# Ten late recurrent outputs move into the query bank of the next attention, and its keys and values spread over two recurrent steps

## The chip, the core and the metric

The kernel runs on one NeuronCore of one Trainium2 chip. The five engines (PE for matmuls and transposes, DVE, ACT, POOL, and SP, which here only issues DMAs) each work through their own instructions in order and wait on semaphores for one another. The metric is the device time of the whole kernel in microseconds, smaller is better, as the median of the runs shown.

## What is computed

Two decoder layers on x of shape (2, 1024, 256), 16 tiles of 128 rows. A layer is attention, cross attention over 154 context rows, and a feed-forward block, each added to x. Only the first two blocks of the second layer are touched: a gated linear recurrence with quantised weights and activations, and a narrow cross attention of 16 heads of 16 columns. `LN` is a layer norm without weights; the query scale of 1/4 is folded into `wq` and `bq`.

```
# recurrence
i, f, g = bitlinear(x, w_i), sigmoid(bitlinear(x, w_f)), bitlinear(x, w_g)
h_t = f_t * h_(t-1) + (1 - f_t) * i_t            # a scan over rows
o   = rmsnorm(h) * g * sigmoid(g)
x   = x + bitlinear(o, w_o)                      # rounds to 8 bits, product, rescale
# narrow cross attention
q, k, v = LN(x) @ Wq + bq, ctx @ Wk + bk, ctx @ Wv + bv
x   = x + softmax(q k^T / 4) v @ Wo + bo
```

## The kernel before

The kernel is written engine by engine: in a block each engine has a function that issues its instructions in a fixed order, and semaphores (`wait`, `at`) tie them together. Two blocks matter.

**The recurrence** (`recurrent`, from 808 us). Its main loop runs over steps k = 0 to 28 on all engines. In step k tile k is multiplied with the three weights (products on PE in `products`, an eviction with rounding on ACT in `evict`), its gates are computed (`forget`, `sig_g` on ACT, `gate`, `new` on DVE, `keep` on POOL), and with a lag of one to three steps it is turned (`scan_turn`), scanned on DVE, turned back (`turn_back`), multiplied with the gate (`u`) and normalised (`zo` on POOL). The tile's output o = k - 13 (`LAG = 13`) is rounded on POOL, turned on PE, evicted on ACT, multiplied with `w_o` on PE and added to x on DVE, with the statistics for the next layer norm (`rowstat`). After tiles 8 and 16 `out_scales` computes the scales of eight outputs at once. Thus steps 0 to 15 carry tiles, 16 to 18 drain them, and 19 to 28 carry outputs only.

An object `nx` of class `CrossNarrow` puts the attention's preparation into the same loop: keys, values and the remainder rows of the values (26 of 154 rows of context lie past the first 128) before step 1, the halves of the weights `wo` and `wq` in steps 15 to 17, and the queries of tile group 0 in steps 18 to 24. The keys are written as a high and a low part in fp32r, as are x and the queries (`kth`/`ktl`, `xh`/`xl`, `qh`/`ql`).

**The attention** (`CrossNarrow.run`, from 917 us). Tiles t = 0 to 15 in pairs, a group g = t // 2. For a group: `normal` (layer norm of a tile into `xn`, on DVE), `turn_x` (PE), `high_x` (ACT), `low_x` (DVE), `queries` (12 products on PE), `high_q` (ACT), `low_q` (DVE), then 12 copies by DMA on SP's queue that lay the heads out (`query_copies`, into `qd`, two buffers). All of a group's turns and products go through one PSUM bank, `Q_BANK`, so groups take turns in it. For a tile: six blocks of `scores` on PE through three banks, each followed by `highest` (the maximum, DVE) and `exp` (ACT); five `turn`s of the probabilities with copies on ACT and DVE; `weigh` with the values; `raw`, `back`, `normalise`, `again`, `high_o`, `low_o`, `output`, `add`. POOL adds the bias to x and gathers the remainder columns (`gather`).

The order of these on each engine is not written out by hand. `order()` is a list planner: each item has an engine, an estimated span and the items it follows; at each turn it takes the item that can start first, plus a hold that some kinds carry (`held`: `high_x` 0.45, `queries` and `high_q` 0.3). The first score of a group follows ("laid", g), an item of 7.5 on SP for the copies. What the planner fixes, the engines then do in that order, whatever the real times are.

## Time and profile before

| | us |
|---|---|
| median of 3 runs (1425.85 to 1431.0) | 1428.05 |
| the profiled execution, own time | 1432.4 |
| its span, first to last instruction | 1430.7 |
| recurrence, 808.2 to 917.2 | 109.0 |
| attention, first score (917.3) to last tile's output (about 1068) | some 151 |

The mean granted clock of TensorE is 0.946 of 2.4 GHz over the whole span. The rows further down are from the trace of that execution: a timeline row gives the start, the duration of a merged group of like instructions, the engine, the line of the kernel, the operation, what it writes and reads with shapes, how many there are, and in brackets how long the engine stood idle before and what released it.

### The profile page before, as it was taken

The page shows a single profiled execution, that of the slowest core. Times are in us where ns is not written, and L with a number is a line of the kernel's source. Part 1 is how long each engine was busy: PE and PEld are TensorE (multiplying, and loading weights), DVE is VectorE, ACT ScalarE, POOL GpSimd, SP SyncE. Part 2 cuts the span into 40 slices and gives each one's busy share as a digit, 9 for nine tenths or more (in the row PEclk, how much of TensorE's full clock was granted, in tenths as well). Part 3 has the DMA queues.
Part 4 walks back from the last instruction along what each step waited for, and adds up shares of the span by engine and source line. Part 5 has one row for each costly group of instructions (what it writes and reads, how often), then busy time and mean ns, then how long its engine had stood idle before and what let it go on. Part 6 is the DMA issues. An engine that isn't in the chain of part 4 may idle for free. (4 is left out here: it accounts for less than half of the span.)

```text
span 1430.7 us, 27678 instructions
## 1 busy us (share of the span) xinstructions
PE 1296.7 (91%) x9691; PEld 1037.2 (72%) x9691; DVE 1010.1 (71%) x2014; ACT 882.9 (62%) x2215; POOL 457.0 (32%) x628
## 2 busy tenths in 40 slices
PE   4979999999699999989999866689988699999997
PEld 3534444436599999977888654578877699999995
DVE  4687878734566665556788687578875688888773
ACT  4427666774476666645121467478873688888883
POOL 5311222218444333326000356311100244444430
PEclk8979999999899999999999987599998799999998
DMA  4655422200000000003000210022203577777755
GB/s 91 189 122 138 68 46 47 47 1 5 30 2 2 1 2 1 2 6 121 1 0 1 75 24 1 23 62 47 51 10 107 187 232 232 232 233 233 230 158 188
DMA packets 97916, 116.15 MB, mean 81 GB/s; under 512 B 23549, under 2 KB 83187, under 8 KB 97779
## 3 DMA queue, kind: packets, MB, share of 16 engines
q1 hardware_dynamic: 88323, 99.83, 25.7%
q0 software_dynamic: 4416, 12.06, 2.6%
q10 hardware_dynamic: 5040, 2.49, 0.7%
q8 instruction: 78, 1.28, 0.4%
q14 instruction: 59, 0.48, 0.1%
HBM read 88.47 MB, written 16.55 MB: 73 GB/s over the span
## 5 line engine op out<-in xcount | busy, mean ns | idle before, releaser
L827 ACT ACTIVATE sa_probs<-ps 128x512 f32<-128x512 f32 (+1 forms) x304 | 154.5, 577 | 87.6 <-PE ps L780 86.4
L851 DVE TENSOR_REDUCE sa_top<-ps 128x2 f32<-128x1024 f32 (+3 forms) x160 | 171.8, 1114 | 40.9 <-PE ps L756 25.5
L2738 PE MATMUL ps<-me_h,me_w_parts 128*128 128x256 f32 x1104 | 140.9, 288 | 4.8 <-issue 2.9
L2738 PEld LDWEIGHTS ps<-me_h,me_w_parts 128*128 128x128 f32 x1104 | 137.3, 193 | 6.4 <-issue 3.1
L2752 PE MATMUL ps<-me_w_parts,me_mid 128*128 128x256 f32 x1104 | 136.3, 283 | 0.0
L2752 PEld LDWEIGHTS ps<-me_w_parts,me_mid 128*128 128x128 f32 x1104 | 132.4, 188 | 0.0
L3246 ACT ACTIVATE room<-ps,cx_top 128x154 f32<-128x154 f32 x256 | 96.6, 391 | 35.4 <-DVE cx_top L3295 34.9
L2819 DVE TENSOR_TENSOR me_w_parts<-me_chunk,me_w_parts 128x1024 fp32r<-128x1024 f32 x92 | 110.4, 1222 | 9.9 <-ACT me_w_parts L2779 8.3
L2803 ACT ACTIVATE me_full<-ps,me_b 128x256 f32<-128x256 f32 x184 | 95.2, 518 | 34.7 <-PE ps L2738 34.5
L2849 DVE TENSOR_TENSOR me_mid<-me_full,me_mid 128x256 fp32r<-128x256 f32 x184 | 89.9, 506 | 34.7 <-ACT me_mid L2805 34.6
L3125 POOL TENSOR_TENSOR room<-room 128x512 f32<-128x512 f32 x64 | 67.1, 1049 | 140.7 <-DVE room L3303 140.6
L753 PE MATMUL ps<-sa_k,sa_q 96*128 96x512 bf16 (+3 forms) x384 | 99.1, 342 | 4.8 <-DVE sa_top L851 3.3
L2697 POOL DMA_INDIRECT moe_results<-me_result,mp_target x46 | 53.0, 1151 | 155.5 <-DVE me_result L2837 149.1
L2779 ACT ACTIVATE me_w_parts<-me_chunk 128x1024 fp32r<-128x1024 f32 x92 | 100.1, 1148 | 0.0
L2805 ACT ACTIVATE me_mid<-ps,me_b 128x256 fp32r<-128x256 f32 x184 | 96.4, 524 | 0.0
L1498 PE MATMUL ps<-f_w_high,f_hid 128*128 128x512 f32 (+1 forms) x320 | 91.5, 371 | 2.0 <-DVE x L1660 2.0
L3295 DVE TENSOR_REDUCE cx_top<-ps 128x2 f32<-128x308 f32 x128 | 59.7, 470 | 46.7 <-PE ps L3165 46.0
L780 PE MATMUL ps<-sa_q,sa_k 99*128 99x512 bf16 (+3 forms) x384 | 89.4, 333 | 1.5 <-DMA sa_q<-sa_neg 0.9
L3910 ACT ACTIVATE cn_p<-ps,cn_top 128x154 f32<-128x154 f32 x256 | 79.1, 409 | 7.6 <-DVE cn_top L3964 7.4
L794 PE MATMUL ps<-sa_probs,v_all 128*32 128x512 f32 (+3 forms) x768 | 81.6, 498 | 1.8 <-ACT sa_o_raw L834 1.1
L753 PEld LDWEIGHTS ps<-sa_k,sa_q 96*128 96x128 bf16 x384 | 35.1, 100 | 62.8 <-DVE sa_top L851 32.5
L724 POOL TENSOR_SCALAR_AFFINE_SELECT sa_probs<-sa_probs 128x512 f32<-128x512 f32 x64 | 40.8, 637 | 103.2 <-ACT sa_probs L827 101.6
(466 smaller groups left out, 3370.5 us busy)
## 6 DMA issues: line engine op xcount, KB each, us to landing
me_chunk<-in_L_ffn_W_dram SPq DMA_DIRECT2D x92, 512.0 KB, 4.1
sa_k<-scr_k SPq DMA_DIRECT2D x48, 128.0 KB, 4.5
sa_q<-scr_q SPq DMA_DIRECT2D x96, 64.0 KB, 4.7
cn_qd<-cn_qh SPq DMA_DIRECT2D x60, 64.0 KB, 2.0
scr_q<-room SPq DMA_DIRECT2D x6, 512.0 KB, 5.6
scr_k<-room SPq DMA_DIRECT2D x6, 512.0 KB, 5.8
me_b<-in_L_ffn_b_dram SPq DMA_DIRECT2D x23, 128.0 KB, 3.6
x<-in_x_dram SPq DMA_DIRECT2D x4, 512.0 KB, 6.0
```

Source lines behind the costliest of these rows:

```text
L753: last = pe.matmul(out[:, a:a + w], self.q_st[0:96, slot, half, h0 + j, q0:q0 + P], self.k_st[0:96, slot, h0 + j, k0:k0 + w], start=True, ...
L827: act.activation(probs[:, step % self.PROBS, h0:h0 + many, 0:w], src[:, :, 0:w], ACT.Exp, scale=DH ** -0.5).then_inc(exped.sem, 1)
L851: dve.tensor_reduce(top2[:, k % 2, k0 // 512, h0:h0 + many, sb % HBLK], src[:, :, 0:w], AX.X, ALU.max).then_inc(freed.sem, 1)
L1498: last = pe.matmul(ps[:, O_BANK + n % RING, 0:w], hid[:, g % 2, net, m, part, cols], wt[:, m, w0:w0 + w], start=(i == 0), stop=(i == len(t ...
L2738: last = pe.matmul(ps[:, MID + n % 4, 0:RT], w[:, u % 2, 0, i, DM * k + P * b:DM * k + P * b + P], h[:, u % 2, j, k, :], start=(m == 0), s ...
L2752: last = pe.matmul(ps[:, OUT + n % 2, 0:D], mid[:, u % 2, b, i, P * a:P * a + P], w[:, u % 2, 1, j, D * b:D * b + D], start=(m == 0), stop ...
L2779: act.activation(part(n, 0), chunk[:, n % BUF, :], ACT.Copy).then_inc(w_high.sem, 1)
L2803: act.activation(full[:, n % 4, :], ps[:, MID + n % 4, 0:RT], ACT.Relu, bias=col).then_inc(s_full.sem, 1)
L2805: act.activation(mid[:, u % 2, b, 0, :], ps[:, MID + n % 4, 0:RT], ACT.Relu, bias=col).then_inc(high.sem, 1)
L2819: dve.tensor_tensor(part(n, 1), chunk[:, n % BUF, :], raw(part(n, 0)), ALU.subtract).then_inc(w_low.sem, 1)
L2849: dve.tensor_tensor(mid[:, u % 2, b, 1, :], full[:, n % 4, :], raw(mid[:, u % 2, b, 0, :]), ALU.subtract).then_inc(low.sem, 1)
L3246: last = act.activation(p[:, h + i, :], ps[:, S_BANK + n % SR, M * i:M * i + M], ACT.Exp, bias=top[:, t % 2, h + i:h + i + 1], accum_out=d ...
```

## The change

1. **Keys and values.** Only the first half of the keys stays ahead of step 0. The second half and the values go behind the products of step 0, the remainder rows of the values behind those of step 1. The keys' copies out of PSUM move from ACT to DVE, the remainder's copies too; the clears of `vm` and `vr` move from ACT to POOL. The waits on them move one step on. The weights' halves move from steps 15 to 17 to steps 2 to 4.
2. **The loop.** It has 22 steps instead of 29. Outputs 0 to 5 stay at steps 13 to 18. The queries of group 0 move from steps 18 to 24 to steps 16 to 19, for which tiles 0 and 1 alone are normalised; tiles 2 and 3, which POOL normalised here, are now normalised on DVE in the attention.
3. **Outputs 6 to 15** move into the attention, in three windows of `Q_BANK`: 6 to 9 behind group 1, 10 to 13 behind group 2, 14 and 15 behind group 3. Each is five items for the planner (`o_round` on POOL, `o_turn`, `o_evict`, `o_product`, `o_add`), and each waits for the `o_add` of the one before it. The next group's `turn_x` waits for the window's last `o_add`.
4. **Their layer norm.** For tiles 6 to 9 and 10 to 15 the reciprocal root is computed on POOL by an integer guess and Newton steps, 16 small operations in a row that each wait for the one before (`o_rstd`); `normal(6)` and `normal(10)` wait for it on DVE.

The diff, cut to what the next section speaks of:

```diff
 def recurrent(c, rec, nx):
-    STEPS = NT + LAG
+    STEPS = NT + 3
+    EARLY = STEPS - LAG
...
-                nx.tensor_keys(pe)
-                for k in range(STEPS):
+                nx.tensor_key(pe, 0)
+                for k in range(STEPS + nx.TAIL):
...
-                nx.scalar_keys(act)
-                nx.scalar_values(act)
...
 class CrossNarrow:
+    TAIL = 3
+    KEPT = NT - 10
+    WINDOWS = {1: range(6, 10), 2: range(10, 14), 3: range(14, 16)}
+    PARTS = ((6, 10), (10, 16))
...
     def tensor_step(self, pe, k):
         if k == 0:
+            self.tensor_key(pe, 1)
+            self.tensor_values(pe)
+        if k == 1:
...
-        if k == 21:
+        if k == 18:
             self.turn_x(pe, 0)
-        if k in (22, 23):
-            self.queries(pe, 0, k - 22)
+        if k == 19:
+            self.queries(pe, 0, 0)
+            self.queries(pe, 0, 1)
...
     def turn_x(self, pe, g):
         self.wait(pe, "xn", PAIR * g + PAIR)
         if g:
             self.wait(pe, "ql", g)
+        if g - 1 in self.WINDOWS:
+            self.wait(pe, "o_add", self.WINDOWS[g - 1][-1] + 1 - self.KEPT)
...
     def vector_step(self, dve, k):
+        if k == 0:
+            self.vector_key(dve, 1)
+        if k == 1:
+            self.vector_rest(dve)
...
+    def o_turn(self, pe, o):
+        n = o - self.KEPT
+        self.wait(pe, "o_round", n + 1)
+        for g, tiles in self.WINDOWS.items():
+            if o == tiles[0]:
+                self.wait(pe, "ql", g + 1)
+        if n:
+            self.wait(pe, "o_add", n)
+        for d in range(KD):
+            last = pe.transpose(self.c.ps[:, self.Q_BANK, P * d:P * d + P], self.zo[:, o, P * d:P * d + P], self.c.ident[:, :])
...
+    def o_add(self, dve, o):
+        n, s, x = o - self.KEPT, self.s, self.c.x[:, o, :]
+        self.wait(dve, "o_product", n + 1)
+        dve.scalar_tensor_tensor(x, self.c.ps[:, self.Q_BANK, D:2 * D], self.unit_o[:, o:o + 1], x, ALU.mult, ALU.add
+                                 ).then_inc(s["o_add"].sem, 1)
...
     def order(self):
...
-            if t >= 4:
-                add(("normal", t, 0), "DVE", 0.36, [("turn_x", t // 2 - 2, 0)] if t >= 6 else [])
+            if t >= 2:
+                add(("normal", t, 0), "DVE", 0.36, ([("turn_x", t // 2 - 2, 0)] if t >= 6 else [])
+                    + [("o_rstd", i, 0) for i, part in enumerate(self.PARTS) if part[0] <= t < part[1]])
...
+            for o in self.WINDOWS.get(g, ()):
+                add(("o_turn", o, 0), "PE", 0.24, [("o_round", o, 0), ("low_q", g, 0)]
+                    + ([("o_add", o - 1, 0)] if o > self.KEPT else []))
+                add(("o_evict", o, 0), "ACT", 0.38, [("o_turn", o, 0)])
+                add(("o_product", o, 0), "PE", 0.24, [("o_evict", o, 0)])
+                add(("o_add", o, 0), "DVE", 0.85, [("o_product", o, 0)])
```

What the planner makes of this shows in the order. First ACT at the start of the attention. `cn_sd` is the root for the layer norm, `cn_p` the exponentials, `cn_pt` the copies of turned probabilities, `cn_oraw` is `raw`, `cn_xh` is `high_x`, `cn_qh` is `high_q`. Before:

```order
L3927 ACTIVATE cn_sd<-cn_ve 128x12
L3597 ACTIVATE cn_xh<-ps 128x512
L3910 ACT_TABLE_LOAD
L3910 ACTIVATE cn_p<-ps,cn_top 128x154 x14
L3916 ACTIVATE cn_pt<-ps 128x512
L3910 ACTIVATE cn_p<-ps,cn_top 128x154 x5
L3916 ACTIVATE cn_pt<-ps 128x512
L3910 ACTIVATE cn_p<-ps,cn_top 128x154 x11
L3608 ACTIVATE cn_qh<-ps,cn_bq 128x256 x2
L3920 ACTIVATE cn_oraw<-ps 128x512
L3916 ACTIVATE cn_pt<-ps 128x512
L3910 ACTIVATE cn_p<-ps,cn_top 128x154 x2
```

And now, with `high_x` and `high_q` of group 1 at its end:

```order
L4058 ACTIVATE cn_sd<-cn_ve 128x4
L4041 ACT_TABLE_LOAD
L4041 ACTIVATE cn_p<-ps,cn_top 128x154 x14
L4047 ACTIVATE cn_pt<-ps 128x512
L4041 ACTIVATE cn_p<-ps,cn_top 128x154 x5
L4047 ACTIVATE cn_pt<-ps 128x512
L4041 ACTIVATE cn_p<-ps,cn_top 128x154 x11
L4051 ACTIVATE cn_oraw<-ps 128x512
L4041 ACTIVATE cn_p<-ps,cn_top 128x154 x2
L4047 ACTIVATE cn_pt<-ps 128x512
L3626 ACTIVATE cn_xh<-ps 128x512
L4047 ACTIVATE cn_pt<-ps 128x512
```

`high_x(1)` has moved from ahead of the first exponential to behind all 32 of tiles 0 and 1. The second place is PE around the first scores of tile 4 (`cn_qd`), with `cn_rest` and `cn_p` the turns, `cn_vm` and `cn_vr` the weighing, `cn_oraw` `back`, `cn_wqh` the queries. Before (the scores of tile 4 are the last two rows but one, and `queries(3)` begins in the last):

```order
L3835 MATMUL ps<-cn_pt,cn_vm 32x128 x16
L3838 MATMUL ps<-cn_pt,cn_vr 128x128 x4
L3801 MATMUL ps<-cn_kd,cn_qd 128x154
L3801 MATMUL ps<-cn_kd,cn_qd 128x308
L3817 MATMUL ps<-ident,cn_p 128x128 x4
L3801 MATMUL ps<-cn_kd,cn_qd 128x308
L3817 MATMUL ps<-ident,cn_p 128x128 x4
L3849 MATMUL ps<-ident,cn_oraw 128x128 x4
L3801 MATMUL ps<-cn_kd,cn_qd 128x308
L3801 MATMUL ps<-cn_kd,cn_qd 128x154
L3544 MATMUL ps<-cn_xh,cn_wqh 128x256
```

And now, from the last of the twelve products of `queries(2)`, which follow the weighing of tile 3, to output 10:

```order
L3576 MATMUL ps<-cn_xh,cn_wql 128x256
L3976 MATMUL ps<-ident,cn_oraw 128x128 x4
L3982 MATMUL ps<-ident,cn_on 128x128 x2
L3671 MATMUL ps<-ident,cn_zo 128x128 x2
L3989 MATMUL ps<-cn_woh,cn_oh 128x256
```

then, behind the six products of that output projection, up to the first scores of tile 4:

```order
L3683 MATMUL ps<-cn_w_o,cn_qt 128x256 x2
L3671 MATMUL ps<-ident,cn_zo 128x128 x2
L3683 MATMUL ps<-cn_w_o,cn_qt 128x256 x2
L3671 MATMUL ps<-ident,cn_zo 128x128 x2
L3928 MATMUL ps<-cn_kd,cn_qd 128x308
L3928 MATMUL ps<-cn_kd,cn_qd 128x154
```

Before, a whole pair of tiles lay between `queries(2)` and tile 4, and `queries(3)` ran during tile 4; now `queries(2)` stands behind tile 3's weighing, and one output projection with the turns of outputs 10 to 12 (`cn_zo`) and the products of the first two (`cn_w_o`) is all that PE has ahead of tile 4.

## Rows read from the trace of the kernel before

**Rows 1.** Busy time by stretch: us, PE, PEld, DVE, ACT, POOL, then PEclk, DMA share, GB/s.
```profile
917.20:943.30 26.10, 21.86 (x184) 19.37 (x184) 17.39 (x37) 16.93 (x47) 4.07 (x6) 0.79 0.14 31
956.70:974.00 17.30, 16.25 (x183) 15.05 (x181) 15.16 (x37) 14.49 (x44) 4.43 (x15) 1.00 0.21 48
```

**Rows 2.** Timeline at the recurrence's head: start, us, engine, line, operation [idle before].
```profile
808.87 3.93 PE L3484 MATMUL ps<-ct,cn_wk 96*128 96x308 f32 x8
...
818.16 1.87 ACT L3576 ACTIVATE cn_vr<-ps 26x64 f32<-26x64 f32 x8
...
818.38 0.48 DVE L2042 SCALAR_TENSOR_TENSOR hg_gate<-ps,hg_unit,room 128x256 f32<-128x256 f32 x1 [9.37 <-ACT room L1926]
```

**Rows 3.** Timeline at the recurrence's end, in order of time.
```profile
892.81 0.17 DVE L141 BATCH_NORM_AGGREGATE x_mv<-x_stats 128x2 f32<-128x6 f32 x1
...
897.34 2.43 POOL L3476 TENSOR_SCALAR cn_xn<-x,x_mv,cn_rstd 128x256 f32<-128x256 f32 x2
...
899.83 1.12 PE L3532 MATMUL ps<-ident,cn_xn 128*128 128x128 f32 x4 [0.42 <-POOL cn_xn L3476]
...
900.98 0.60 ACT L3597 ACTIVATE cn_xh<-ps 128x512 fp32r<-128x512 f32 x1 [1.49 <-PE ps L3532]
...
902.65 0.66 DVE L3627 TENSOR_TENSOR cn_xl<-ps,cn_xh 128x512 fp32r<-128x512 f32 x1
...
910.59 2.51 SPq L3433 DMA_DIRECT2D cn_qd<-cn_ql  x4
...
915.17 0.48 DVE L2052 SCALAR_TENSOR_TENSOR x<-ps,hg_unit_o,x 128x256 f32<-128x256 f32 x1 [0.35 <-PE ps L1831]
...
917.28 0.72 PE L3801 MATMUL ps<-cn_kd,cn_qd 96*128 96x308 f32 x2 [2.15 <-PEq L1766]
```

**Rows 4.** Timeline of the attention's first tiles, in order of time.
```profile
920.81 3.42 ACT L3910 ACTIVATE cn_p<-ps,cn_top 128x154 f32<-128x154 f32 x11
...
929.65 0.60 ACT L3916 ACTIVATE cn_pt<-ps 128x512 f32<-128x512 f32 x1 [2.15 <-PE ps L3817]
...
934.17 5.12 SPq L3433 DMA_DIRECT2D cn_qd<-cn_qh  x8
...
936.13 0.61 ACT L3597 ACTIVATE cn_xh<-ps 128x512 fp32r<-128x512 f32 x1
...
939.35 2.52 SPq L3433 DMA_DIRECT2D cn_qd<-cn_ql  x4
...
940.29 0.84 ACT L3608 ACTIVATE cn_qh<-ps,cn_bq 128x256 fp32r<-128x256 f32 x2 [2.19 <-PE ps L3544]
...
943.31 0.48 PE L3801 MATMUL ps<-cn_kd,cn_qd 96*128 96x308 f32 x2 [0.25 <-DMA cn_qd<-cn_ql]
...
956.66 0.46 PE L3801 MATMUL ps<-cn_kd,cn_qd 96*128 96x308 f32 x2
...
974.00 0.46 PE L3801 MATMUL ps<-cn_kd,cn_qd 96*128 96x308 f32 x2
```

**Rows 5.** Timeline, single operations that give prices.
```profile
908.44 0.44 PE L1825 MATMUL ps<-ident,hg_zo 128*128 128x128 f32 x2 [0.44 <-ACT hg_qt L1898]
...
913.49 0.47 ACT L1898 ACTIVATE hg_qt<-ps,hg_magic 128x256 bf16<-128x256 f32 x1 [0.78 <-PE ps L1825]
...
913.92 0.48 DVE L2052 SCALAR_TENSOR_TENSOR x<-ps,hg_unit_o,x 128x256 f32<-128x256 f32 x1 [0.36 <-PE ps L1831]
...
914.32 0.42 DVE L133 BATCH_NORM_STATS2 x_stats<-x 128x6 f32<-128x256 f32 x1
...
921.11 0.46 DVE L3964 TENSOR_REDUCE cn_top<-ps 128x2 f32<-128x308 f32 x1
```

**Rows 6.** Busy time by stretch again, with the granted clock behind POOL.
```profile
876.00:884.00 8.00, 4.79 (x38) 3.57 (x37) 5.50 (x16) 5.81 (x18) 4.64 (x10) 1.00 0.00 1
884.00:908.00 24.00, 17.89 (x69) 11.48 (x66) 14.29 (x51) 11.28 (x32) 16.99 (x23) 0.50 0.00 1
```

More of the change, by code:

```diff
@@ L141, in average, with done @@
         dve.bn_aggr(self.mv[:, t, :], self.stats[:, t % 2, :]).then_inc(self.averaged.sem, 1)
-    def done(self):
-        self.measured.passed(NT)
-        self.averaged.passed(NT)
+    def done(self, tiles=NT):
+        self.measured.passed(tiles)
+        self.averaged.passed(tiles)
 class LayerNorm:
@@ L1871, in _ @@
                 turn(0)
-                nx.tensor_keys(pe)
-                for k in range(STEPS):
+                nx.tensor_key(pe, 0)
+                for k in range(STEPS + nx.TAIL):
                     if k + 1 < STEPS:
@@ L1903, in _ @@
                 evict(0)
-                nx.scalar_keys(act)
-                nx.scalar_values(act)
-                for k in range(STEPS):
+                for k in range(STEPS + nx.TAIL):
                     if 0 <= k - 2 < NT:
@@ L2008, in _ @@
                 at(dve, "scale", 1)
-                for k in range(STEPS):
+                nx.vector_key(dve, 0)
+                for k in range(STEPS + nx.TAIL):
                     if k in ROW_STEPS:
@@ L3613, in vector_step @@
         s, mv = self.s, self.c.rowstat.mv
+        if k == 0:
+            self.vector_key(dve, 1)
+        if k == 1:
+            self.vector_rest(dve)
+        if k == 16:
+            dve.wait_ge(self.c.rowstat.averaged.sem, self.c.rowstat.averaged.at(2))
+            dve.tensor_scalar(self.ve[:, 0:2], mv[:, 0:2, 1], EPS, None, ALU.add).then_inc(s["shifted"].sem, 1)
+        if k == 17:
+            self.wait(dve, "rooted", 1)
+            dve.reciprocal(self.rstd[:, 0:2], self.sd[:, 0:2]).then_inc(s["inverted"].sem, 1)
@@ L3614, in vector_step @@
         if k == 18:
-            dve.wait_ge(self.c.rowstat.averaged.sem, self.c.rowstat.averaged.at(4))
-            dve.tensor_scalar(self.ve[:, 0:4], mv[:, 0:4, 1], EPS, None, ALU.add).then_inc(s["shifted"].sem, 1)
+            self.low_x(dve, 0)
         if k == 19:
-            self.wait(dve, "rooted", 1)
-            dve.reciprocal(self.rstd[:, 0:4], self.sd[:, 0:4]).then_inc(s["inverted"].sem, 1)
-        if k == 22:
-            self.low_x(dve, 0)
-        if k == 24:
-            self.low_q(dve, 0)
+            self.low_q(dve, 0)
@@ new lines, in o_evict, with o_product @@
+    def o_evict(self, act, o):
+        n = o - self.KEPT
+        self.wait(act, "o_turn", n + 1)
+        act.activation(self.qt[:, :], self.c.ps[:, self.Q_BANK, 0:D], ACT.Identity, bias=self.magic[:, 1:2]
+                       ).then_inc(self.s["o_evict"].sem, 1)
+    def o_product(self, pe, o):
+        self.wait(pe, "o_evict", o - self.KEPT + 1)
+        for d in range(KD):
+            last = pe.matmul(self.c.ps[:, self.Q_BANK, D:2 * D], self.qt[:, P * d:P * d + P], self.w_o[:, d, :],
+                             start=(d == 0), stop=(d == KD - 1))
+        last.then_inc(self.s["o_product"].sem, 1)
@@ new lines, in o_var, with o_rstd, then @@
+    def o_var(self, dve, i):
+        a, s = slice(*self.PARTS[i]), self.s
+        self.wait(dve, "o_mean", self.PARTS[i][1] - self.KEPT)
+        dve.tensor_scalar(self.ve[:, a], self.c.rowstat.mv[:, a, 1], EPS, None, ALU.add).then_inc(s["o_var"].sem, 1)
+        self.wait(dve, "o_var", i + 1)
+        dve.tensor_scalar(self.half[:, a], self.ve[:, a].bitcast(I32), 1, None, ALU.arith_shift_right).then_inc(s["o_half"].sem, 1)
+    def o_rstd(self, pool, i):
+        a, s, link = slice(*self.PARTS[i]), self.s, self.o_link
+        v, y, w = self.ve[:, a], self.guess[:, a], self.work[:, a]
+        def then(instruction):
+            instruction.then_inc(link.sem, 1)
+            pool.wait_ge(link.sem, link.next())
+        self.wait(pool, "o_half", i + 1)
+        then(pool.tensor_scalar(y.bitcast(I32), self.half[:, a], -1.0, float(0x5f3759df), ALU.mult, ALU.add))
+        for n in range(4):
+            then(pool.tensor_tensor(w, y, y, ALU.mult))
+            then(pool.tensor_tensor(w, w, v, ALU.mult))
+            then(pool.tensor_scalar(w, w, -0.5, 1.5, ALU.mult, ALU.add))
+            if n < 3:
+                then(pool.tensor_tensor(y, y, w, ALU.mult))
+        pool.tensor_tensor(self.rstd[:, a], y, w, ALU.mult).then_inc(s["inverted"].sem, 1)
@@ L3686, in order @@
             add(("laid", g, 0), "SP", 7.5, [("low_q", g, 0)] + behind)
+            for o in self.WINDOWS.get(g, ()):
[4 more added lines that the diff above has]
+                add(("o_add", o, 0), "DVE", 0.85, [("o_product", o, 0)])
+                for i, part in enumerate(self.PARTS):
+                    if o == part[1] - 1:
+                        add(("o_var", i, 0), "DVE", 0.3, [("o_add", o, 0)])
         add(("m_bias_turn", 0, 0), "PE", 0.15, [("low_q", NPAIR - 1, 0)])
@@ L3940, in _ @@
                         self.high_x(act, t)
+                    elif what == "o_evict":
+                        self.o_evict(act, t)
                     elif what == "m_w_t":
```

189 lines of the change are left out of this document (120 added, 69 removed).

## The prediction

> **What bounds the kernel now.** I read the mean granted clock, then the busy time by stretch, then the timelines of each engine from 808 to 985 us, then the waits of SP's queue. The chain of waits that ended last begins only at 1089 us, so for the two stages that are touched (the recurrence from 808 us, the attention from 917 us) the timelines must stand in for it. The attention has two gears. From 917.2 to 943.3, with its pipeline filling, PE is busy 21.86 of 26.1 us at a mean clock of 0.79. From 956.7 to 974.0 it is busy 16.25 of 17.3 us at full clock: PE bound, one pair of tiles in 17.3 us [rows 1]. The tail of the recurrence has no full engine: each late output is a chain of round, turn, evict, product, add of which one engine works at a time, 1.25 us each (913.92 to 915.17) [rows 3, 5].
>
> What feeds the attention is a second chain. The queries of group g (tiles 2g and 2g+1) go through ACT (`high_q`), and then through 12 copies issued on SP's queue. These took 5.12 + 2.52 us in a row, from 934.17 to 941.87, and the first score of tile 2 started at 943.31, 1.44 us after the last was issued [rows 4]. `high_q` takes 0.84 us [rows 4]. So **first score of tile 2g = start of `high_q(g)` + 0.84 + 7.70 + 1.44 = 10.0 us** when SP is free. Now this hardly shows: PE waited 0.25 us for group 1 and not at all for group 2 (956.66) and group 3 (974.00) [rows 4], because each group's queries are computed a whole pair of tiles ahead.
>
> **The change: the recurrence's head.** The second half of the keys (half of 3.93 us) and the values leave the place ahead of the first step [rows 2]. Without ACT's clears, four key copies and the value copy, ACT's first sigmoid can follow the second eviction at once: the first gate moves from 818.38 to about 815, 3.4 us. DVE gets two key copies after it (128x308 each; the nearest row, a reduction of that shape out of PSUM, has 0.46 [rows 5]) and the eight remainder copies that took ACT 1.87 us [rows 2]. No row shows these on DVE: between 8 times the 0.17 of a small DVE operation [rows 3] and ACT's time, 1.3 to 1.9 us; I take 1.3, for they have only 64 columns. DVE is in an unbroken run there with the new rows, so both count: 3.4 - 0.8 - 1.3 = 1.3 us gained, between 0.7 and 3.4. The weight halves moved from steps 15 to 17 to steps 2 to 4 run on POOL and ACT, which wait for others in those steps: 0, and at most 1.5 us if POOL's scaling were in the way of `keep`.
>
> **The recurrence's tail.** Outputs 6 to 15 leave (the add of output 15 stands at 915.17) [rows 3]. What then ends last is group 0's own chain. Its rows of before are queued behind outputs; without them: the reciprocal follows output 4's statistics (892.81) at 893.0, POOL's two normalisations take 2.43 to 895.6, the turn 1.12, `high_x` 0.60 and `low_x` 0.66, with their hops to 898.2 [rows 3]; twelve products at half clock some 2.9 (901.1), `high_q` 0.84 [rows 4], and SP's eight copies twice 2.51 to 907.1 [rows 3]. With 1.44 to land the first score starts at 908.5 instead of 917.28: 8.8 us. Bounds: 6 (the products waiting behind output 5) to 10 (block entry hidden too). **Head and tail together: 10 us gained.**
>
> **The added work in the attention.** Ten outputs, each 2 transposes and 2 products on PE (the two transposes 0.44 end to end at full clock, and as much again for the products; in a dense stream I take 0.5 for the four), one eviction on ACT of 0.47, and 0.9 on DVE (0.48 add, 0.42 statistics and the aggregate, overlapped) [rows 5]: PE +5, ACT +4.7, DVE +9 us. POOL gets ten roundings and two chains of 16 tiny dependent operations; it waited most of the stage, but `normal(6)` stands on DVE ahead of `low_x(2)` and waits for the first chain. No row has such an operation: between a small one on DVE, 0.17, and POOL's 1.2 for 256 columns [rows 3], 2.7 to 19 us a chain. With 4 columns I take 4, of which 3 lie beside the tile's exponentials: 1 us.
>
> **The moved work, on which it turns.** Group 1's turn was ready when the attention began, because POOL had normalised tiles 2 and 3 in the recurrence, and ACT did its `high_x` first of all. Now DVE normalises them, so `high_x(1)` is not ready at the start, and the fragment of ACT's order shows it behind every exponential of tiles 0 and 1, where `high_x(2)` stood. The three windows of outputs then keep each later group behind them: `queries(2)` stands after `weigh(3)` and `queries(3)` after tile 5's turns. PE's order ahead of tile 4 shows what is left to cover the 10 us: one tile's projection and outputs 10 to 12. PE is in order, so scores of tile 4 cannot go ahead. So the distance of a whole pair is gone for groups 1, 2 and 3:
> - Tiles 0, 1. ACT went from its first exponential (920.81) to `high_x(2)` (936.13) in 15.3 us, of which 2.15 was a wait behind `queries(1)` and 0.84 `high_q(1)` [rows 4]; 12.3 are left. The table load can now run while the copies land, so the first exponential comes some 1.7 us after the first score instead of 3.5. From `high_x` to `high_q` it was 940.29 - 936.13 = 4.2 [rows 4]. `high_q(1)` thus starts 1.7 + 12.3 + 4.2 = 18.2 us after the first score, and tile 2 starts at **28.2**, where it was 26.0.
> - Tiles 2, 3. The same with 1.1 ahead of the first exponential: 1.1 + 12.3 + 4.2, plus 2 evictions 0.9, plus the POOL chain 1, plus `weigh(3)` ahead of the queries, 2 us of which half lies beside `low_x`: 20.5, and 10.0: **30.5**.
> - Tiles 4, 5. 1.1 + 12.3 + 4.2 + 0.5 + 10.0: **28.1**.
> Tile 6 starts 86.8 us after tile 0 instead of 974.00 - 917.28 = 56.7: 30 us late. Part returns: at 974.0, tile 5's weighing and projection and `queries(4)` were still to do, and now they are done by then: 7 us, an estimate from the 16.25 us that PE works on a pair with its queries. Groups 4 and later run ahead again as before. **Net 23 us lost**; the bounds are 14 (each phase limited by ACT's 12 us alone, nothing added by weighing or POOL) and 30 (the POOL chain at half its upper bound).
>
> **The clock.** After 8 us in which PE was busy 60% the grant fell to 0.50 for 24 us [rows 6]. The three gaps look like that stretch. Work at half clock is partly hidden under ACT and DVE, so it is 0 to 5 us for each gap (10 us of a refill at half clock); I count 1 each, 3 in all, since ACT and not PE sets the pace of a refill. The Trainium skill (TensorE: Matmul & The Clock Gate, section "HAM oscillation — how this bites in real kernels") says that a loop whose matmuls wait for a transfer in every round falls back to half clock in every round; taken at its word, that is the upper bound of these three. The trace of before agrees for the thin tail of the recurrence; its attention had no such gap.
>
> **The sum.** -10 (earlier start) + 23 (gaps) + 3 (clock) = +16 us; the work added to PE, ACT and DVE lies in the gaps and in the phases above and is not counted again. The profiled execution took 1432.4 us (span 1430.7), so it would be 1448; the median of the runs shown is 1428.05, and the difference is set on that: **1444 us**.
>
> **The rivals.**
> - *The clock falls in every gap and stays* (for: rows 6; against: the refills are bound by ACT). Three times 5 instead of three times 1, of which ACT and DVE cover a quarter: 9 us more, 1453.
> - *Short phases* (for: ACT was busy 14.49 us in the pair from 956.7 with all its queries [rows 1]; against: weighing and POOL stand in the way). Loss 14 and no clock: -10 + 14 = +4: 1432, no change that can be told.
> - *The copies stay covered* (the other side, faster). If the outputs and projections between `high_q(g)` and tile 2g fill 10 us on PE, only the added work counts: -10 + 5 = -5: 1423. It decides at a wait on the copies below 2 us ahead of tiles 2, 4 and 6. For: in before that wait was 0.25. Against: before tile 4 stand only about 4 us of PE work.
>
> **How the numbers follow.** Forecast 0.62 (its own range 1434 to 1451), falling clock 0.16, short phases 0.12, covered copies 0.10. A measurement of this kernel tells 0.3% from no change, 4.3 us. Slower by more: 0.78; within: 0.12; faster: 0.10. The range leaves out the covered copies and the end of the falling clock: 1428 to 1457.
>
> **What would show it.** The first score of the attention near 907 (917.28). Waits of PE on `cn_qd` ahead of tiles 2, 4 and 6, several us each, and first scores of these near 935, 967 and 995 (943.31, 956.66, 974.00). SP's copies of groups 1 to 3 some 30 us apart, of later groups 17. Mean clock below 1.00 between 930 and 990. Wrong it would be if tile 4 starts within 20 us of tile 2: then the order covers the copies, and the early start is the result. If the attention starts after 912, a step of the tail is longer than its row.

## The result, and the profile after

The kernel with the change took 1463.49 us in the median of 4 runs (1456.36 to 1465.37), the kernel before 1427.26 beside it (4 runs, 1425.85 to 1431.0): a ratio of 1.024, with a 95% interval from 1.0201 to 1.028. It is 36 us slower, where 16 were forecast (1444, with a range of 1428 to 1457). The profiled execution of after took 1463.2 us (span 1461.1, mean granted clock 0.936); that of before took 1432.4, so between the two executions it is 31.

The scores say in one row each where it went. This is the view of one line of the kernel (duration min/median/max in ns, first and last start in us, forms): before, then after.

```profile
L3801 PE MATMUL ps<-cn_kd,cn_qd x160: 233/346/624, 917.3 to 1061.5; 96*128 96x308 f32 x96, 96*128 96x154 f32 x64
```
```profile
L3928 PE MATMUL ps<-cn_kd,cn_qd x160: 232/348/625, 910.0 to 1090.9; 96*128 96x308 f32 x96, 96*128 96x154 f32 x64
```

The first score comes 7.3 us earlier, the last 29.4 later. From first to last it is 180.9 us, where it was 144.2. I call this length the scores' span below; it is the number by which the runs are told apart. What follows the last score is not in it: in before and in after the last product of the last output projection starts 14.1 us behind (in before at 1075.7, so that the attention ends near 1076 and not near 1068).

Busy time by stretch of after, the answer to [rows 1], each row from about the first score of one pair of tiles to that of the next (us, PE, PEld, DVE, ACT, POOL, granted clock, DMA share, GB/s):

```profile
910.00:938.80 28.80, 23.70 (x188) 19.08 (x188) 18.17 (x40) 17.16 (x47) 7.87 (x16) 0.80 0.12 28
938.80:975.10 36.30, 26.43 (x199) 21.39 (x199) 22.47 (x54) 17.34 (x48) 8.07 (x32) 0.78 0.13 31
975.10:1005.30 30.20, 23.27 (x155) 18.94 (x156) 18.04 (x41) 15.82 (x45) 3.52 (x16) 0.78 0.11 27
1021.00:1038.30 17.30, 16.26 (x182) 15.07 (x182) 14.57 (x34) 14.43 (x44) 2.45 (x4) 1.00 0.19 47
```

Three pairs take 28.8, 36.3 and 30.2 us with no engine full; the last row is a later pair, 17.3 us and bound by PE as before. The timeline of after, the answer to [rows 4]:

```profile
910.00 1.54 PE L3928 MATMUL ps<-cn_kd,cn_qd 96*128 96x308 f32 x5 [5.79 <-DMA cn_qd<-cn_ql]
...
928.71 0.84 ACT L3637 ACTIVATE cn_qh<-ps,cn_bq 128x256 fp32r<-128x256 f32 x2 [1.71 <-PE ps L3576]
...
929.58 5.24 SPq L3448 DMA_DIRECT2D cn_qd<-cn_qh  x8
...
938.82 1.56 PE L3928 MATMUL ps<-cn_kd,cn_qd 96*128 96x308 f32 x5 [1.84 <-DMA cn_qd<-cn_ql]
...
955.35 0.59 ACT L3626 ACTIVATE cn_xh<-ps 128x512 fp32r<-128x512 f32 x1
...
958.64 0.65 PE L3948 MATMUL ps<-ident,cn_rest 128*128 128x128 f32 x4 [2.10 <-POOL cn_rest L3903]
...
963.38 0.36 PE L3576 MATMUL ps<-cn_xh,cn_wqh 128*128 128x256 f32 x1
...
965.08 0.84 ACT L3637 ACTIVATE cn_qh<-ps,cn_bq 128x256 fp32r<-128x256 f32 x2 [0.82 <-PE ps L3576]
...
975.09 0.75 PE L3928 MATMUL ps<-cn_kd,cn_qd 96*128 96x308 f32 x2 [2.62 <-DMA cn_qd<-cn_ql]
...
994.13 0.84 ACT L3637 ACTIVATE cn_qh<-ps,cn_bq 128x256 fp32r<-128x256 f32 x2 [1.71 <-PE ps L3576]
...
1005.27 1.40 PE L3928 MATMUL ps<-cn_kd,cn_qd 96*128 96x308 f32 x5
```

Tiles 0, 2, 4 and 6 start at 910.00, 938.82, 975.09 and 1005.27. Each `high_q` (L3637) starts 10 to 11 us ahead of its tile, and comes 19 to 26 us after the first score of the pair in front. PE's waits on the copies themselves are short, 1.84 and 2.62 us ahead of tiles 2 and 4 and none ahead of tile 6: the rest of the gap is spread over many small waits, in work that could have stood beside the next pair's scores and does not.

POOL of after, around the gathers of tiles 3 and 5:

```profile
952.55 0.20 POOL L3715 TENSOR_SCALAR cn_guess<-cn_half 128x4 int32<-128x4 int32 x1 [5.08 <-DVE cn_half L3704]
...
957.08 0.20 POOL L3722 TENSOR_TENSOR cn_rstd<-cn_guess,cn_work 128x4 f32<-128x4 f32 x1
...
957.90 0.59 POOL L3903 COPY cn_rest<-cn_p 128x416 f32<-128x416 f32 x1
...
1001.09 0.20 POOL L3715 TENSOR_SCALAR cn_guess<-cn_half 128x6 int32<-128x6 int32 x1 [17.34 <-DVE cn_half L3704]
...
1006.42 0.53 POOL L3903 COPY cn_rest<-cn_p 128x416 f32<-128x416 f32 x1
```

The chain of small operations takes 4.7 us (952.55 to 957.28, one start every 0.28 us) and stands ahead of tile 3's gather on POOL, for which PE then waits the 2.10 us of the row at 958.64. The second chain waits 17.34 us for the statistics of output 15, with tile 5's gather behind it.

The recurrence's head of after, the answer to [rows 2], and below it the start of group 0's chain, the answer to [rows 3]:

```profile
808.13 1.89 DVE L1958 TENSOR_SCALAR hg_spread<-x_mv 128x8 f32<-128x8 f32 x1 [0.32 <-PEq L1403]
...
809.05 0.95 POOL L3464 MEMSET cn_vr<- 128x1024 f32 x1
...
815.77 0.48 DVE L2047 SCALAR_TENSOR_TENSOR hg_gate<-ps,hg_unit,room 128x256 f32<-128x256 f32 x1 [3.71 <-ACT room L1930]
...
821.71 1.97 DVE L3596 COPY cn_vr<-ps 26x64 f32<-26x64 f32 x8
...
826.66 0.42 DVE L2027 TENSOR_TENSOR hg_u<-ps,hg_gate 128x256 f32<-128x256 f32 x1
...
894.55 2.44 POOL L3497 TENSOR_SCALAR cn_xn<-x,x_mv,cn_rstd 128x256 f32<-128x256 f32 x2 [0.49 <-DVE cn_rstd L3652]
...
902.54 0.84 ACT L3637 ACTIVATE cn_qh<-ps,cn_bq 128x256 fp32r<-128x256 f32 x2 [3.75 <-PE ps L3576]
...
905.96 2.51 SPq L3448 DMA_DIRECT2D cn_qd<-cn_ql  x4
```

### The profile page after: what moved, and what is told of

Its sections match the earlier page's. It is cut to its first block and busy times, and to the rows that moved or that the text cites. A ratio compares the mean times of both kernels' runs of the same rounds, so it can differ in the third digit from the quotient of the medians.

```text
span 1461.1 us, 27698 instructions
## 1 busy us (share of the span) xinstructions
PE 1312.1 (90%) x9691; PEld 1046.8 (72%) x9691; DVE 1020.4 (70%) x2032; ACT 879.2 (60%) x2201; POOL 465.9 (32%) x664
## 5 line engine op out<-in xcount | busy, mean ns | idle before, releaser
L2809 ACT ACTIVATE me_full<-ps,me_b 128x256 f32<-128x256 f32 x184 | 95.3, 518 | 35.0 <-PE ps L2744 34.9
L754 PEld LDWEIGHTS ps<-sa_k,sa_q 96*128 96x128 bf16 x384 | 35.0, 100 | 62.8 <-DVE sa_top L852 32.1
```

What stands on the lines that cost most here:

```text
L754: last = pe.matmul(out[:, a:a + w], self.q_st[0:96, slot, half, h0 + j, q0:q0 + P], self.k_st[0:96, slot, h0 + j, k0:k0 + w], start=True, ...
L2809: act.activation(full[:, n % 4, :], ps[:, MID + n % 4, 0:RT], ACT.Relu, bias=col).then_inc(s_full.sem, 1)
```

## The experiments

My theory after the result: the order alone makes the loss. Each of groups 1 to 3 gets its turn, queries and copies only behind the pair in front, so that pair and chain run one after the other instead of side by side. The rivals: the work of the ten outputs, the copies, POOL's chain, TensorE's clock, and the recurrence's head. "To before" is the ratio to the kernel before on the same chip, with its 95% interval; the last column is the scores' span in the profiled execution. The intervals of e3, e4, e7 and e10 overlap that of after, so a few us between those five are not clear of the noise.

| run | edit | median us | to before | scores' span |
|---|---|---|---|---|
| before | | 1427.26 to 1430.18 | 1 | 144.2 |
| after | | 1463.49 | 1.024 (1.0201 to 1.028) | 180.9 |
| e1_head_only | before + the head | 1430.94 | 0.9993 (0.9972 to 1.0013) | 143.3 |
| e2_no_late | after - outputs 6 to 15 | 1427.11 | 0.9978 (0.9958 to 0.9999) | 147.9 |
| e3_short_chain | after, POOL's chains cut | 1457.54 | 1.0183 (1.0144 to 1.0222) | 177.7 |
| e4_copies_split | after, copies on two queues | 1461.98 | 1.0212 (1.0173 to 1.0251) | 182.3 |
| e5_after_held | after, other order | 1427.20 | 0.9977 (0.9961 to 0.9993) | 146.7 |
| e6_early_pair1 | after, tiles 2, 3 normalised early | 1446.73 | 1.0117 (1.0082 to 1.0152) | 169.6 |
| e7_warm | after, PE kept busy in the gaps | 1459.87 | 1.0206 (1.0164 to 1.0247) | 179.8 |
| e8_before_held | before, other order | 1419.91 | 0.9932 (0.9907 to 0.9957) | 136.8 |
| e9_before_serial | before, chains made late | 1463.77 | 1.0239 (1.0201 to 1.0276) | 178.9 |
| e10_gather_first | after, chain behind the gather | 1462.11 | 1.0212 (1.0175 to 1.0248) | 184.7 |
| e11_late4_held | four late outputs, other order | 1427.18 | 0.9976 (0.9956 to 0.9996) | 139.8 |
| e12_late2_held | two late outputs, other order | 1417.74 | 0.9916 (0.9887 to 0.9946) | 133.0 |

**The parts of the change.** First the head alone, on the kernel before: the keys and values spread over steps 0 and 1, the clears on POOL, DVE for the copies, the weights' halves in steps 2 to 4.

```diff
-                nx.tensor_keys(pe)
+                nx.tensor_key(pe, 0)
...
+                    nx.tensor_scan(pe, k)
...
-                nx.scalar_keys(act)
-                nx.scalar_values(act)
...
+                nx.vector_key(dve, 0)
```

> The kernel before with the first part of the change alone: keys and values spread over steps 0 and 1, their copies on VectorE, the clears on GpSimd, the weight halves in steps 2 to 4; loop and outputs as before. The prediction's step gave 1.3 us gained (0.7 to 3.4), so 1426 against 1427.3. The theory now: in the trace of after the first gate stands 2.6 us earlier (815.77 against 818.38), but the product of step 2 with the gate at 826.66 against 826.54, so nothing is left by then and 0.5 us is lost by step 13; this kernel then takes 1427 to 1428. If the head were where the unforeseen 20 us went, it would take over 1435.

1430.94 us, a ratio that holds 1. The gate of step 0 comes 7.3 us after the recurrence's first DVE operation (816.32 after 808.98), in before 10.2 (818.38 after 808.19), but that first operation is as slow as in after, in the timeline of e1:

```profile
808.98 1.90 DVE L1953 TENSOR_SCALAR hg_spread<-x_mv 128x8 f32<-128x8 f32 x1 [0.32 <-PEq L1402]
...
826.27 0.42 DVE L2022 TENSOR_TENSOR hg_u<-ps,hg_gate 128x256 f32<-128x256 f32 x1
```

The same product in before:

```profile
826.54 0.41 DVE L2022 TENSOR_TENSOR hg_u<-ps,hg_gate 128x256 f32<-128x256 f32 x1
```

Counted from that first operation, the first `hg_u`, the product with the gate, still comes 1.1 us earlier than in before (17.3 against 18.4 us). So the head does not make the loss, and its 1 us is too little for the medians to tell.

Then everything but the outputs:

```diff
-    WINDOWS = {1: range(6, 10), 2: range(10, 14), 3: range(14, 16)}
-    PARTS = ((6, 10), (10, 16))
+    WINDOWS = {}
+    PARTS = ()
```

> After, with outputs 6 to 15 left out altogether (rounding, turns, evictions, products, adds, statistics, both chains on GpSimd; tiles 6 to 15 are normalised with statistics of an earlier stage); everything else stands as in after, also the normalisation of tiles 2 and 3 in the attention. Theory (the windows keep the later groups' queries back): first score near 910, tile 2 some 28 us later, then pairs of 17.3 us again, about 5 us less than before: 1422 (1418 to 1426). If the loss came from the start of the attention, the clock or the recurrence, it would stay above 1440.

The loss is gone: 1427.11, a span of 147.9. Tile 2 is still late (27.8 us after tile 0), the pairs behind it are not (15.7 and 17.0). The loss belongs to the windows of outputs, then; but the planner also made another order for the rest, so this run does not tell the outputs' work from their place.

**POOL's chain.** Without the Newton steps:

```diff
-        for n in range(4):
-            then(pool.tensor_tensor(w, y, y, ALU.mult))
...
-        pool.tensor_tensor(self.rstd[:, a], y, w, ALU.mult).then_inc(s["inverted"].sem, 1)
+        pool.tensor_scalar(self.rstd[:, a], y, 1.0, None, ALU.mult).then_inc(s["inverted"].sem, 1)
```

> After, with the Newton steps of both reciprocal roots left out: 2 small operations on GpSimd instead of 17, so the root is only the first guess. Order on all engines unchanged. Theory: the first chain (952.55 to 957.24) holds the gather of tile 3 back by some 4 us, of which TensorE waited 2.1; the second (1001.09 to 1005.75) holds the gather of tile 5 back, which other waits cover: 2 to 5 us gained, 1460. The rival, that the chains on GpSimd are what the prediction missed, gives 10 us or more: 1453 or less.

6 us less than after in the median, 3.2 in the scores' span, where 2 to 5 were expected and 10 by the rival. Tile 4 starts 32.8 us after tile 2 instead of 36.3. The timeline of e3: the gather is early and PE waits for it no more, but now PE stands 3.10 us for the copies.

```profile
951.76 0.54 POOL L3897 COPY cn_rest<-cn_p 128x416 f32<-128x416 f32 x1
...
954.67 0.66 PE L3942 MATMUL ps<-ident,cn_rest 128*128 128x128 f32 x4 [0.16 <-DVE cn_pt L4097]
...
970.68 0.63 PE L3922 MATMUL ps<-cn_kd,cn_qd 96*128 96x308 f32 x1 [3.10 <-DMA cn_qd<-cn_ql]
```

The other way to clear the gather, the chain behind it:

```diff
-            if t in (2, 4):
+            if t in (3, 5):
                 add(("o_rstd", t // 2 - 1, 0), "POOL", 3.5, [("gather", t, 0), ("o_var", t // 2 - 1, 0)])
```

> After, with GpSimd's two chains each put behind one more gather (tile 3's and tile 5's), so that the gather of tile 5 no longer waits for output 15's statistics; the planner knows it. If tile 5's late weighing were what kept the 7 us from being returned, 5 us gained or more: 1458 or less. Theory: tile 5's weighing comes earlier but takes the place of group 4's queries, which then come later: 1459 to 1466.

1462.11, as after. Tile 4 now follows tile 2 by 30.1 us, and tile 6 tile 4 by 27.1; but tile 8 follows tile 6 by 31.1, where it was 15.5. The chain moved the loss into the next pair. As far as these two runs tell, a few us of 36 lie with POOL's chain, in its length, not in its place.

**The copies.** Four of the twelve copies on ACT's queue:

```diff
-                    self.sync_queries(sp, g, (0, 1, 2))
+                    self.sync_queries(sp, g, (0, 1) if g < 4 else (0, 1, 2))
...
                         self.high_q(act, t)
+                        if t < 4:
+                            if t >= 2:
+                                self.wait(act, "s", 6 * PAIR * (t - 1))
+                            self.query_copies(act, t, 2)
```

> After, with 4 of the 12 copies of groups 1, 2 and 3 issued on ScalarE's queue beside the other 8 on SyncE's; order unchanged. Theory (the copies stand exposed ahead of tiles 2 and 4): 10.0 us from high_q to the first score become 7.5 at tiles 2 and 4; at tile 6 nothing, since queries(4) end only at 1005.27: 5 us gained, 1458 (1456 to 1461). If the copies are hidden and other waits set the starts, no change: 1463.

A miss: no gain that can be told (1461.98; 5 us were expected). The timeline of e4, first ahead of tile 2, then ahead of tile 4:

```profile
927.45 2.94 SPq L3448 DMA_DIRECT2D cn_qd<-cn_qh  x4
...
930.43 2.52 SPq L3448 DMA_DIRECT2D cn_qd<-cn_ql  x4
...
961.16 3.72 ACTq L3448 DMA_DIRECT2D cn_qd<-cn_qh  x4
```

The last copy is issued at 932.95, and tile 2 starts at 935.97 with no wait for it: PE had outputs and a projection in front. Ahead of tile 4 ACT spends 3.72 us on issuing, and the projection that waits for ACT comes that much later (PE waited 3.14 us for `low_o`). Ahead of tile 2, shorter copies uncover what runs beside them. Ahead of tile 4 the edit brings a cost of its own, so this run does not price the copies alone.

**The clock.** Products that feed nothing, 4 ahead of each step of PE's work in a gap and 12 ahead of the next scores:

```diff
+                    if gap and what in ("back", "again", "output", "o_turn", "o_product"):
+                        for _ in range(4):
+                            pe.matmul(ps[:, S_BANK, 0:D], self.w_o[:, 0, 0:P], self.w_o[:, 0, :], start=True, stop=True)
                     if what == "scores":
+                        if gap:
+                            for _ in range(12):
...
```

> After, with products on TensorE that nobody reads, added only between the last turn of a pair's probabilities and the first score of the next pair (4 ahead of each back, again, output and late output's item, 12 ahead of the first scores of tiles 2, 4 and 6; 128x256 bf16 into a free bank). They keep the engine busy where it waits. The forecast's 1 us a gap at half clock: 0 to 3 us gained, 1462. The rival of a falling clock: the three gaps cost up to 5 us each at half clock, 9 us or more gained: 1454 or less.

The window of e7 over the second gap (columns as above):

```profile
943.00:975.00 32.00, 26.76 (x241) 21.44 (x241) 21.01 (x52) 15.89 (x46) 8.01 (x32) 0.95 0.11 26
```

The grant is 0.95 here, and 1.00 over the pair of tiles 2 and 3 itself (935.9 to 969.1), where after had 0.78. That pair takes 33.3 us instead of 36.3, and tile 6 comes 2.9 us sooner after tile 0 than in after (92.3 against 95.3); 1.9 of this is lost again in the next pair. The gain is 3.6 us in the median and 1.1 in the scores' span, net of what the added products take themselves: ahead of tile 6 the twelve of them last 1.24 us, with no wait behind them. So the clock is some 1 to 4 us of the 36.

**Group 1 ready at the start.** Tiles 2 and 3 normalised by POOL in steps 17 and 19 of the recurrence again:

```diff
-        if k == 17:
-            self.wait(pool, "inverted", 1)
-            for t in (0, 1):
+        if k in (17, 19):
+            self.wait(pool, "inverted", 1 if k == 17 else 2)
+            for t in (k - 17, k - 16):
...
-            if t >= 2:
+            if t >= 4:
                 add(("normal", t, 0), "DVE", 0.36, [...])
```

> After, with tiles 2 and 3 normalised by GpSimd in the recurrence again, so that group 1's turn is ready at the attention's start as before. Theory: tile 2 starts 16 to 20 us after tile 0 instead of 28.8, and the windows still hold groups 2 and 3 back, so most of it is lost again at tile 4: 5 to 10 us gained, 1455. If the normalisation of tiles 2 and 3 were what the loss hangs on: 20 us or more, below 1443.

17 us less than after, more than the 5 to 10 expected, less than the rival's 20. Tile 2 follows tile 0 by 18.5 us instead of 28.8; tiles 4 and 6 come 36.2 and 29.4 us after the pair in front, as in after. The scores' span is 11.3 us shorter: one gap taken away is one gap's worth, and the other two stay. The rest of the 17 lies outside it: in the profiled executions the recurrence began 3.5 us earlier in e6, and the first score came 3.0 us sooner after that.

**The order alone, from both sides.** In e5 all of the change stays, every item, wait and dependency; only the planner's table of holds is another, so that the same instructions come out in another order. Many kinds of items move at once.

```diff
-        held = {"queries": 0.3, "high_q": 0.3, "high_x": 0.45, "low_x": 0.15, "raw": -0.3}
+        held = {"queries": 0.1, "high_q": -0.73, "high_x": 0.45, "low_x": -0.28, "raw": -0.13, "normal": -0.04,
+                "o_var": -0.28, "o_turn": -0.12, "low_o": -0.29, "o_product": -0.61, "o_evict": -0.77, "again": -0.27,
+                "add": 0.59, "o_rstd": -1.23, "high_o": -0.81, "turn_x": -0.4}
```

> After with every item and wait kept, and only the planner's holds changed (high_q, o_evict, o_product, o_turn, turn_x, low_x and others carry negative holds, so the chain through Q_BANK goes ahead of other work that could start as early). Theory (the loss lies in the order, by which each group's queries come after the pair before it has been worked off, not in the added work): the distances between first scores of tiles 2, 4 and 6, now 28.8, 36.3 and 30.2, fall to about 20 each; 25 to 35 us gained, 1432 (1425 to 1440). If the chains of outputs themselves are too long for the bank, whatever the order: 1450 or more.

In e9 the kernel before gets one dependency more, and no output moves: the turns of groups 1 to 3 are planned behind the last exponential of the pair in front.

```diff
             add(("turn_x", g, 0), "PE", 0.42, [("normal", t, 0) for t in (2 * g, 2 * g + 1) if t >= 4]
-                + ([("low_q", g - 1, 0)] if g > 1 else []))
+                + ([("low_q", g - 1, 0)] if g > 1 else []) + ([("exp", 2 * g - 1, ns - 1)] if g < 4 else []))
```

> The kernel before, no output moved, with one thing added for the planner alone: the turns of groups 1, 2 and 3 come after the last exponential of the pair ahead of them. Theory (what costs is that a pair of tiles no longer covers the next group's queries and copies): distances of 26 to 28 us between tiles 0, 2, 4 and 6 instead of 26.0, 13.4 and 17.3, and next to nothing of it returned afterwards, so 20 to 27 us lost: 1451. By the prediction's return of 7 us it would be 1446. If the loss came from the outputs' work, from GpSimd's chains or from the clock: no change, 1428.

e5 takes back all of it: 1427.20, a span of 146.7. The windows of e5 over what were the gaps, and SP's copies of groups 1 to 3:

```profile
926.00:946.00 20.00, 18.51 (x194) 16.29 (x194) 17.96 (x43) 15.14 (x44) 6.74 (x23) 1.00 0.23 55
946.00:966.00 20.00, 16.91 (x151) 14.14 (x150) 17.97 (x46) 14.93 (x42) 4.08 (x16) 1.00 0.15 36
```
```profile
916.38 5.06 SPq L3448 DMA_DIRECT2D cn_qd<-cn_qh  x8
...
936.82 5.10 SPq L3448 DMA_DIRECT2D cn_qd<-cn_qh  x8
...
958.17 5.06 SPq L3448 DMA_DIRECT2D cn_qd<-cn_qh  x8
```

The copies of group 1 start 8 us after the first score (908.23), where they started 19.6 after it in after; the clock is full, PE is busy 85 to 93% and DVE 90%. e9 makes the same loss with none of the change: 1463.77, a span of 178.9. The first scores of its tiles 0, 2, 4 and 6 stand at 913.40, 946.38, 977.87 and 1009.93, that is 33.0, 31.5 and 32.1 us apart. The line of the scores and the timeline ahead of tile 2 in e9:

```profile
L3801 PE MATMUL ps<-cn_kd,cn_qd x160: 231/353/628, 913.4 to 1092.3; 96*128 96x308 f32 x96, 96*128 96x154 f32 x64
```
```profile
936.34 0.84 ACT L3608 ACTIVATE cn_qh<-ps,cn_bq 128x256 fp32r<-128x256 f32 x2 [0.82 <-PE ps L3544]
...
937.20 5.19 SPq L3433 DMA_DIRECT2D cn_qd<-cn_qh  x8
...
942.44 2.50 SPq L3433 DMA_DIRECT2D cn_qd<-cn_ql  x4
...
946.38 1.57 PE L3801 MATMUL ps<-cn_kd,cn_qd 96*128 96x308 f32 x5 [6.16 <-DMA cn_qd<-cn_ql]
```

From `high_q` to the score it is 10.04 us, and here, with no outputs to do, 6.16 of it show as a wait. I had expected 1451 for e9, by the same too small phases as in the prediction. The two runs together settle the cause: a late chain costs some 34 us in the scores' span with or without the outputs (178.9 against 144.2 in e9 and before, 180.9 against 146.7 in after and e5), and with an early chain the outputs add only 2.5 to the span of before. Which of e5's many moves it takes is not shown; that the chain's place is enough is shown by e9.

**What the change is worth in a good order.** The kernel before with holds found in the same way:

```diff
-        held = {"queries": 0.3, "high_q": 0.3, "high_x": 0.45, "low_x": 0.15, "raw": -0.3}
+        held = {"queries": 0.3, "high_q": -0.5, "high_x": 0.45, "low_x": -1.21, "raw": 0.06, "low_o": -0.87, "low_q": -0.03,
+                "back": 0.03, "high_o": -0.19, "normal": 0.07}
```

> The kernel before with other holds of the planner alone, found for it in the same way as those of the reordered after: a control for what reordering gives by itself. TensorE is busy 16.25 of 17.3 us in the steady pairs, so only the filling of the pipeline can gain: 0 to 5 us, 1424. If it gains 15 us or more, what the reordered after gains says nothing about the change.

1419.91, 7 to 10 us under before, where 1424 was expected. Its rows for the scores, and those of e12 below:

```profile
L3801 PE MATMUL ps<-cn_kd,cn_qd x160: 232/343/624, 913.4 to 1050.2; 96*128 96x308 f32 x96, 96*128 96x154 f32 x64
```
```profile
L3929 PE MATMUL ps<-cn_kd,cn_qd x160: 231/345/626, 912.2 to 1045.2; 96*128 96x308 f32 x96, 96*128 96x154 f32 x64
```

So e5 is not the change's gain but the order's: against e8 its scores take 9.9 us more, and the attention starts 9.2 us earlier after the recurrence's first DVE operation (98.9 against 108.1). Ten late outputs give back in the attention what they save in the recurrence, and e5's interval lies above e8's; where the rest of the 7.3 us between their medians lies was not tried.

Fewer late outputs, with group 1 normalised early as in e6: four, as two in each of the windows of groups 2 and 3, and two, one each behind groups 3 and 4. Both have holds of their own.

```diff
-    KEPT = NT - 10
-    WINDOWS = {1: range(6, 10), 2: range(10, 14), 3: range(14, 16)}
-    PARTS = ((6, 10), (10, 16))
+    KEPT = 12
+    WINDOWS = {2: (12, 13), 3: (14, 15)}
+    PARTS = ((12, 16),)
```

> A version that might beat both: after with four late outputs instead of ten (12 and 13 behind group 2, 14 and 15 behind group 3), tiles 2 and 3 normalised by GpSimd in the recurrence, one chain for tiles 12 to 15, and holds of its own. Theory: the attention starts some 8 us earlier than before, as in the reordered before the pairs keep 17.3 us, and the late work costs 3 to 5 us: 1417 (1412 to 1423), against 1419.9 for before with new holds.

```diff
+    KEPT = 14
+    WINDOWS = {3: (14,), 4: (15,)}
+    PARTS = ((14, 16),)
```

> The same with two late outputs, 14 behind group 3 and 15 behind group 4. Theory: the attention starts some 5 us earlier than before, the late work costs 1 to 2 us: 1416 (1411 to 1422).

e11 took 1427.18 and missed its 1417. Its span of 139.8 flatters it: the last product of its last output projection starts 20.8 us after the last score (1071.0 after 1050.2), in the other runs 13 to 15. e12 took 1417.74, the fastest here, 0.8% under before (0.9887 to 0.9946). It is not told apart from e8, whose interval overlaps it; whether two late outputs are worth anything beside a better order stays open.

## Why the prediction was right in direction and too low

**The mechanism: right.** The sum rested on late chains of groups 1 to 3, and e9 and e5 show that these make the loss. The formula of 10.0 us from `high_q(g)` to the tile held: 10.11 for tile 2 and 10.01 for tile 4 in after, 10.04 and 10.00 in e9. For tile 6 it was 11.1, since there `queries(4)` stood on PE in front.

**The earlier start: -7.3 where -10 was said.** The tail was read well. Normalisation, `high_q` and copies stand within 1.5 us of where the rows of before put them: the last copies end at 908.47, the forecast was 907.1. In this execution the head gave nothing: by step 2 `hg_u` is at 826.66, where it was at 826.54. What goes with it is the granted clock in the first 8 us of the recurrence, 0.57 in this execution of after and 0.79 in those of before and of e5. Windows of before, of after and of e5:

```profile
808.20:816.20 8.00, 8.00 (x63) 6.22 (x66) 0.53 (x2) 5.87 (x11) 2.64 (x9) 0.79 0.76 192
```
```profile
808.10:816.10 8.00, 7.81 (x28) 5.50 (x29) 3.41 (x5) 4.02 (x6) 4.33 (x13) 0.57 0.76 191
```
```profile
809.30:817.30 8.00, 7.97 (x39) 6.53 (x40) 3.71 (x6) 4.02 (x6) 4.33 (x13) 0.79 0.76 191
```

In e1, at 0.79 as well, `hg_u` came 1.1 us earlier, and 1.3 was the head's term. Counted from the recurrence's first DVE operation, the first score comes after 101.9 us in after and 101.7 to 101.8 in e3, e4 and e10, at a grant of 0.57 to 0.59, and after 98.9 to 99.1 in e2, e5, e6 and e7, at 0.79. In before it came after 109.1, in e8 and e9, whose recurrence is the same, after 108.1 and 108.3. So at an equal clock the attention starts 9 to 10 us earlier, close to the forecast, and most of the 2.7 that lack goes with the execution; no run changed the clock alone there, and whether the other executions of after had the low grant is not known. Inside the head single prices were off. The gate is 2.6 us earlier (815.77 against 818.38 in [rows 2]), but the remainder copies took 1.97 us on DVE and not 1.3, the two key copies 1.06 and not 0.8, and `hg_spread` 1.89 where it took 0.34 before. I had put the eight copies near the small DVE operations, when ACT's own 1.87 for the same copies was the nearer row.

**The phases: right in kind, one mis-sized.** 28.8, 36.3 and 30.2 us stand against 28.2, 30.5 and 28.1, so tile 6 is 38.6 us late where 30, and 3 for the clock, were said. The term that failed is that of tiles 2 and 3, 5.8 us too small. From tile 2 to `high_x(2)` it took 16.5 us (938.82 to 955.35; forecast 14.3), and from there to `high_q(2)` 9.7 (to 965.08; forecast 6.2). POOL's chain, of 17 operations and not 16, had the forecast size, 4.7 against 4, but I let 3 of it lie beside the exponentials, and it stood ahead of tile 3's gather: PE waited for the gather, and behind that wait stood the weighing of tile 3, and behind this `queries(2)` (958.64 to 963.38). With the chain cut (e3) the phase took 32.8, so the chain's price there was some 3.5 us and not 1; what makes the other 2.3 was not tried. I had looked at who waits for `normal(6)` on DVE, and not at what is queued behind the chain on POOL itself.

**The return: wrong by 5 us.** 7 us were to come back after tile 6, and 1.9 did (from tile 6 to the last score row 85.6 us instead of 87.5). The pair from tile 6 took 15.5 us (tile 8 starts at 1020.75), 1.9 less than a pair of before. The 7 was an estimate from busy time. The one pair behind a gap that the rows showed, from 943.31 to 956.66 [rows 4], took 13.4 and so gave back 4; e9 gave back 5.2 of its 39.8. Why after returned less than e9 was not tried.

**The clock: right, as far as e7 tells.** 3 us said, 1 to 4 by e7. The gaps do run at 0.78 to 0.80, a mix of the two levels. The Trainium skill (TensorE: Matmul & The Clock Gate, section "HAM oscillation — how this bites in real kernels") tells of loops that lose their full clock at each wait for a transfer. The trace agrees that the grant falls in each gap, and e7 shows that here it is a by-product of the gap and not its price.

**The level: 4 to 5 us.** I set the time on the median, 4 us under the profiled execution of before. That execution was 5 us above its median, and the one of after at its median. The sum was short by 14 between the executions (2.7 start, 5.5 phases, 5.1 return, and 1.2 behind the last score); the other 5 of the miss are this difference.

**The rivals.** The falling clock was put at 1453, nearer to the time than the forecast, but by a mechanism that e7 rules out at that size: 9 us or more were to come back, and 3.6 did. Short phases did not come. The covered copies, 1423, did not come either, because tile 4 started 36 us after tile 2; e5 shows that it was a matter of the order: there the copies are covered, and it is 1427. The bound of 30 for the net loss in the gaps was too narrow: 36.7 us were lost from first to last score.

## What to carry to other kernels

Where a stage runs on a chain that must be started one round ahead, look first at whether the change leaves that round of distance, and count a lost distance as a whole phase for each round, not as the wait that the trace then shows: here the waits on the copies were 4.5 us and the loss 36. A list planner's order is an input like any other: before a change is judged, both kernels deserve an order found for them, since a table of holds alone moved after by 36 us and before by 7 to 10. And for an operation placed on a free engine, read what is queued behind it on that engine, not only who waits for its result.
